# A new order of the calls on the four compute engines of a fused recurrent, routed and gated network

**Trace summary.** How to read it: one execution, slowest core, us unless ns; L and a number is a source line. 1 busy time by engine, 2 the same in 40 slices (tenths; PEclk the granted TensorE clock), 3 DMA queues, 4 the chain that set the end, 5 groups by cost and what they waited for, 6 DMA issues and landing times.

```text
span 189.7 us, 2901 instructions
## 1 busy us (share of the span) xinstructions
PE 173.7 (92%) x957; PEld 138.0 (73%) x957; DVE 144.8 (76%) x371; ACT 124.3 (65%) x207; POOL 69.9 (37%) x65
## 2 busy tenths in 40 slices
PE   7899999799869999999999999999899999799940
PEld 6455773589748888898788998787788876476930
DVE  0699999999999999899999966748723664972271
ACT  3896677964057698827887332678976587985720
POOL 1020003730124549355033236272538256572520
PEclk9999999999999999999999999999999999999996
DMA  4869402010000002000000000000001000101002
GB/s 117 260 187 426 207 2 83 16 41 3 0 0 0 5 0 55 0 3 0 0 0 2 3 0 0 0 3 0 2 0 57 3 2 0 55 0 55 0 3 59
DMA packets 6704, 7.83 MB, mean 41 GB/s; under 512 B 544, under 2 KB 5664, under 8 KB 6432
## 3 DMA queue, kind: packets, MB, share of 16 engines
q1 hardware_dynamic: 6688, 7.63, 12.2%
HBM read 6.58 MB, written 1.05 MB: 40 GB/s over the span
## 4 chain that ended last, share of the span: by engine, by line
PE 66%; DVE 22%; issue 6%; ACT 3%; POOL 1%; POOLq 0%; DVEq 0%; ACTq 0%
PE c_bank L1430 37%; DVE state L878 8%; PE y_bank L1335 7%; PE b_bank L1364 5%; DVE read L888 3%; PE b_bank L1359 3%; PE sum_bank L1430 2%; DVE stats L923 2%; PE rep_bank L1322 2%; PE c_bank L1266 2%; PE b_bank L1430 1%; PE b_bank L1391 1%; DVE direct L866 1%; PE y_bank L1342 1%; PE c_bank L1272 1%
## 5 line engine op out<-in xcount | busy, mean ns | idle before, releaser
L878 DVE TENSOR_TENSOR_SCAN state<-rep_bank,keep 128x256 f32<-128x256 f32 x62 | 38.5, 671 | 0.1
L347 POOL TENSOR_TENSOR rstd<-varied,power 128x4 f32<-128x4 f32 x15 | 15.7, 1045 | 56.9 <-DVE varied L937 56.8
L1335 PEld LDWEIGHTS y_bank<-attend_pack,read 128*128 128x128 f32 x256 | 32.0, 192 | 3.4 <-DVE read L888 1.8
L1335 PE MATMUL y_bank<-attend_pack,read 128*128 128x128 f32 x256 | 33.1, 276 | 0.4 <-DVE read L888 0.2
L591 ACT ACTIVATE hid<-c_bank,scales_pack 128x512 f32<-128x512 f32 x31 | 21.2, 685 | 0.0
L1430 PE MATMUL c_bank<-hid_even_high,hidden_rounded 128*128 128x512 f32 x64 | 19.7, 419 | 1.0 <-ACT gate L574 0.9
L356 POOL TENSOR_TENSOR hid_odd_low<-hid,hid_odd_high 128x512 fp32r<-128x512 f32 x12 | 16.1, 1350 | 9.5 <-ACT hid L591 9.5
L888 DVE TENSOR_TENSOR read<-state,query 128x512 f32<-128x512 f32 x28 | 18.8, 688 | 0.1
L585 ACT ACTIVATE hid_odd_high<-c_bank,scales_pack 128x512 fp32r<-128x512 f32 x16 | 11.1, 691 | 11.6 <-PE c_bank L1430 11.4
L1430 PE MATMUL c_bank<-hid_odd_low,hidden_rounded 128*128 128x512 f32 (+1 forms) x64 | 18.1, 391 | 0.4 <-DVE hid_odd_low L1033 0.4
L1430 PE MATMUL c_bank<-hid_even_low,hidden_rounded 128*128 128x512 f32 x64 | 18.4, 396 | 0.0
(11 more groups left out here) (195 smaller groups left out, 368.5 us busy)
## 6 DMA issues: line engine op xcount, KB each, us to landing
hidden_pack<-hidden SPq DMA_DIRECT2D x2, 1024.0 KB, 10.0
xt<-x_tok SPq DMA_DIRECT2D x4, 256.0 KB, 2.8
xT_lent<-x_chan SPq DMA_DIRECT2D x3, 256.0 KB, 4.8
mlp_pack<-mlp SPq DMA_DIRECT2D x1, 768.0 KB, 7.0
out<-xT_lent SPq DMA_DIRECT2D x3, 256.0 KB, 2.3
attend_pack<-attend SPq DMA_DIRECT2D x1, 640.0 KB, 4.6
metric_pack<-metric SPq DMA_DIRECT2D x1, 448.0 KB, 5.6
xT_lent<-x_chan SPq DMA_DIRECT2D x2, 128.0 KB, 2.7
```

The source lines that it names most:

```text
L347: nc.gpsimd.tensor_tensor(rstd[n][:], varied[n][:], power[:], ALU.pow).then_inc(ln_rstd[n], 1)
L878: ins = nc.vector.tensor_tensor_scan(state[:, e % STATES, at], rep_bank[e % 2][:, at], keep[:, a * T + s * SEQ:a * T + (s + 1) * SEQ], 0.0 ...
L1335: ins = nc.tensor.matmul(y1_bank[:, tile(j)], read[:, e % READS, tile(j)], out_w_rep_sb[:, e, :], start=(e == 0 and j == 0), stop=False, s ...
```

**Starting point.**

- time, median of 3 runs: 192.02 us (191.69 to 192.2)
- the profiled execution: time / span: 191.49 / 189.7 us
- granted TensorE clock, mean: 0.992
- TensorE matmuls busy: 173.7 us, 92%
- VectorE busy: 144.8 us, 76%
- ScalarE busy: 124.3 us, 65%
- GpSimd busy: 69.9 us, 37%
- chain that ended last: TensorE 66%, VectorE 22%, issue 6%, ScalarE 3%

**Computes.**

```python
x = layernorm(x + recurrence(x))   # k = sigmoid(x key_w.T + key_b); v, q = x vq_w.T
                                   # state_t = k_t * state_(t-1) + (1 - k_t) * v_t, per head 8 x 8
                                   # (q_t . state_t) out_w.T + out_b
x = layernorm(x + (x @ W[idx] + b[idx]))        # idx = argmax(log_softmax(logits) + gumbel(u))
x = layernorm(x + metric_attention(x))          # no softmax: (p M p.T) p per head, then mixer
h = silu(x @ w1.T * w1_s) * (x @ w2.T * w2_s)   # 128 -> 512
h = gelu(h @ h1.T * h1_s); h = gelu(h @ h2.T * h2_s)   # 512 -> 512, twice
x = layernorm(x + h @ w3.T * w3_s)              # 512 -> 128
```

**Modification.** The calls of the four compute engines stand in a new order; the calls themselves, their semaphores, shapes and buffers are the same, and the order of the DMA queue is too. Some 190 lines of the four lists move. The listing has the parts up to the middle of the kernel and the last group on ScalarE; the lists between them are reordered in the same manner, among them on TensorE `up_of(2, 0)` ahead of `gate_of(2, 0)` and `up_of(3, 1)` ahead of `gate_of(3, 1)`.

```diff
@@ GpSimd
     low_product(1, 0)
     low_product(1, 1)
-    inverse_std(1, 2)
     low_gelu(1, 1, 0)
+    centre_last(0)
+    attend_residual(3)
     low_gelu(1, 1, 1)
-    attend_residual(3)
+    low_gelu(1, 1, 2)
     inverse_std(2, 2)
-    low_gelu(1, 1, 2)
+    low_gelu(1, 2, 0)
     inverse_std(0, 3)
-    low_gelu(1, 2, 0)
     low_gelu(1, 2, 1)
-    centre_last(0)
     inverse_std(1, 3)
     low_product(2, 0)
     low_product(2, 1)
     inverse_std(3, 0)
...
@@ ScalarE, the first loads
+    first_value(0)
     cast_rows(0)
-    first_value(0)
     first_keep(0)
     first_value(1)
     first_high(0)
     first_high(1)
+    first_query()
     first_keep(1)
-    first_query()
     cast_rows(1)
     routing(0)
     routing(1)
...
@@ ScalarE, first and second group
+    routing(3)
+    projected(5)
+    projected(6)
+    copy_proj_metric()
+    high_values(1, 0)
     sum_low_halves(0)
     round_weights(0)
-    projected(5)
-    projected(6)
+    high_values(1, 1)
     projected(7)
-    high_values(1, 0)
-    high_values(1, 1)
+    projected(8)
     sum_low_halves(1)
-    projected(8)
     projected(9)
+    projected(10)
     norm_out(0, 0)
-    projected(10)
     move_x1(0)
-    copy_proj_metric()
     silu_table(1)
     projected(11)
+    sum_low_halves(2)
     high_values(2, 0)
-    sum_low_halves(2)
+    norm_out(1, 0)
     high_values(2, 1)
-    norm_out(1, 0)
     move_x2(0)
     move_heads(0)
     move_mixed(0)
     round_weights(1)
+    round_weights(2)
     norm_out(2, 0)
     high_x3(0)
     norm_out(0, 1)
     silu(0, 0)
     silu(0, 1)
     move_x1(1)
...
@@ ScalarE, last group
     whole_gelu(2, 2, 3)
     high_x3(3)
+    silu(3, 0)
     narrow_out(2)
-    silu(3, 0)
+    high_product(3, 0)
     silu(3, 1)
-    high_product(3, 0)
     silu(3, 2)
     high_product(3, 1)
     silu(3, 3)
...
     whole_gelu(3, 1, 1)
-    keep_residual(3)
     high_gelu(3, 1, 2)
     whole_gelu(3, 1, 2)
     high_gelu(3, 1, 3)
     whole_gelu(3, 1, 3)
+    keep_residual(3)
     high_gelu(3, 2, 0)
...
@@ VectorE
     scan(0, 2)
     read_state(0, 0)
     read_state(0, 1)
+    read_state(0, 2)
+    low_values(0, 1)
     scan(0, 3)
-    low_values(0, 1)
+    scan(0, 4)
+    read_state(0, 3)
+    scan(0, 5)
     route_on(0)
-    read_state(0, 2)
-    read_state(0, 3)
-    scan(0, 4)
-    scan(0, 5)
-    route_on(1)
     read_state(0, 4)
+    value_steps(1)
     read_state(0, 5)
     scan(0, 6)
     scan(0, 7)
     read_state(0, 6)
     read_state(0, 7)
-    value_steps(1)
+    route_on(1)
+    low_values(1, 0)
     route_on(2)
     direct_product(0)
+    low_values(1, 1)
     route_on(3)
-    low_values(1, 0)
-    low_values(1, 1)
+    scan(1, 0)
     norm_sum(0, 0)
     route_on(4)
     norm_stats(0, 0)
...
+    scan(1, 1)
     norm_shift(0, 0)
+    read_state(1, 0)
+    read_state(1, 1)
+    scan(1, 2)
     value_steps(2)
-    read_state(1, 0)
-    scan(1, 1)
-    scan(1, 2)
-    direct_product(1)
+    scan(1, 3)
     norm_sum(1, 0)
     norm_stats(1, 0)
     norm_moments(1, 0)
     norm_varied(1, 0)
-    scan(1, 3)
+    read_state(1, 3)
+    direct_product(1)
     norm_shift(1, 0)
-    read_state(1, 1)
     scan(1, 4)
+    read_state(1, 4)
     scan(1, 5)
-    read_state(1, 3)
+    low_values(2, 0)
     scan(1, 6)
-    read_state(1, 4)
     scan(1, 7)
     mask_gram(0)
     read_state(1, 6)
-    low_values(2, 0)
     read_state(1, 7)
+    scan(2, 0)
+    residual_of_metric(0)
+    read_state(2, 0)
     low_values(2, 1)
-    residual_of_metric(0)
-    scan(2, 0)
     norm_sum(2, 0)
     top_remainder()
     norm_stats(2, 0)
+    rounding_flag()
     norm_moments(2, 0)
-    rounding_flag()
     norm_varied(2, 0)
-    direct_product(2)
+    scan(2, 1)
+    norm_shift(2, 0)
     norm_sum(0, 1)
-    norm_shift(2, 0)
     norm_stats(0, 1)
-    read_state(2, 0)
     norm_moments(0, 1)
     norm_varied(0, 1)
-    scan(2, 1)
+    direct_product(2)
     low_x3(0)
     norm_shift(0, 1)
     read_state(2, 1)
     scan(2, 2)
+    value_steps(3)
+    product(0, 0)
+    product(0, 1)
     scan(2, 3)
-    product(0, 0)
     read_state(2, 3)
-    product(0, 1)
     norm_sum(1, 1)
-    norm_stats(1, 1)
-    norm_moments(1, 1)
-    norm_varied(1, 1)
     product(0, 2)
     product(0, 3)
+    norm_stats(1, 1)
+    low_product(0, 2)
+    norm_moments(1, 1)
+    low_product(0, 3)
+    norm_varied(1, 1)
+    low_values(3, 0)
     norm_shift(1, 1)
-    low_product(0, 2)
-    low_product(0, 3)
     scan(2, 4)
+    read_state(2, 4)
     scan(2, 5)
-    read_state(2, 4)
-    value_steps(3)
-    direct_product(3)
     scan(2, 6)
+    scan(2, 7)
+    scan(3, 0)
+    scan(3, 1)
     mask_gram(1)
     read_state(2, 6)
-    scan(2, 7)
     read_state(2, 7)
-    low_values(3, 0)
+    read_state(3, 0)
+    read_state(3, 1)
     residual_of_metric(1)
-    scan(3, 0)
+    scan(3, 2)
     low_gelu(0, 1, 3)
     norm_sum(2, 1)
     norm_stats(2, 1)
     norm_moments(2, 1)
-    read_state(3, 0)
-    scan(3, 1)
...
@@ TensorE
+        mix(0)
+        sum_query(2)
+        through_metric(0)
+        attend(1, 5)
         metric_out(0)
         attend(1, 6)
         attend(1, 7)
+        replicate(2, 2)
         attend_direct(1)
-        replicate(2, 2)
-        transposes(0, 2)
-        attend(2, 0)
 
     def with_weights(form):
         exact[0] = form
+        transposes(0, 2)
         replicate(2, 3)
+        attend(2, 0)
         gate_of(0, 0)
         gate_of(0, 1)
+        attend(2, 1)
         up_of(0, 0)
+        transposes(1, 0)
         up_of(0, 1)
-        transposes(1, 0)
-        replicate(2, 4)
-        attend(2, 1)
         gate_of(0, 2)
+        gate_of(0, 3)
         routed(1)
         up_of(0, 2)
+        sum_query(3)
+        up_of(0, 3)
         attend(2, 2)
-        up_of(0, 3)
-        gate_of(0, 3)
+        replicate(2, 4)
         attend(2, 3)
         replicate(2, 5)
-        sum_query(3)
         hidden(0, 1, 0)
+        hidden(0, 1, 1)
+        hidden(0, 1, 2)
         transposes(1, 1)
-        hidden(0, 1, 1)
-        heads_of(1)
         replicate(2, 6)
         attend(2, 4)
         replicate(2, 7)
-        gram_of(1)
-        hidden(0, 1, 2)
-        mix(1)
-        hidden(0, 1, 3)
-        through_metric(1)
+        heads_of(1)
         replicate(3, 0)
         attend(2, 5)
+        replicate(3, 1)
+        gram_of(1)
+        hidden(0, 1, 3)
+        mix(1)
+        replicate(3, 2)
+        attend(2, 6)
+        replicate(3, 3)
+        through_metric(1)
+        attend(2, 7)
         metric_out(1)
...
```

More of the change, by code:

```diff
@@ L416, in _ @@
             inverse_std(3, 0)
+            scale_last(0)
             low_gelu(2, 1, 0)
-            scale_last(0)
             low_gelu(2, 1, 1)
             low_gelu(2, 1, 2)
+            low_gelu(2, 2, 0)
             inverse_std(2, 3)
-            low_gelu(2, 2, 0)
             low_gelu(2, 2, 1)
-            inverse_std(3, 1)
             centre_last(1)
-            scale_last(1)
             low_product(3, 0)
             low_product(3, 1)
+            inverse_std(3, 1)
+            scale_last(1)
             inverse_std(3, 2)
@@ L660, in _ @@
             move_x1(1)
+            high_values(3, 0)
+            high_values(3, 1)
+            silu(0, 2)
             high_product(0, 0)
             high_product(0, 1)
-            silu(0, 2)
             silu(0, 3)
@@ L666, in _ @@
             high_product(0, 3)
+            keep_residual(0)
+            high_gelu(0, 1, 0)
+            whole_gelu(0, 1, 0)
             norm_out(1, 1)
             move_x2(1)
-            high_gelu(0, 1, 0)
-            whole_gelu(0, 1, 0)
+            high_gelu(0, 1, 1)
+            high_gelu(0, 1, 2)
+            whole_gelu(0, 1, 1)
             move_heads(1)
[L672 to L676, removed]
             move_mixed(1)
             whole_gelu(0, 1, 2)
-            round_weights(2)
             high_gelu(0, 1, 3)
             whole_gelu(0, 1, 3)
-            keep_residual(0)
             high_gelu(0, 2, 0)
@@ L693, in _ @@
             narrow_out(0)
+            move_x1(2)
             silu(1, 0)
             silu(1, 1)
-            move_x1(2)
-            high_product(1, 0)
             silu(1, 2)
             silu(1, 3)
+            high_product(1, 0)
             high_product(1, 1)
+            move_x2(2)
             high_product(1, 2)
             high_product(1, 3)
+            move_heads(2)
+            high_gelu(1, 1, 0)
+            whole_gelu(1, 1, 0)
             keep_residual(1)
[L704 to L707, removed]
             move_mixed(2)
             high_gelu(1, 1, 1)
+            high_gelu(1, 1, 2)
             whole_gelu(1, 1, 1)
-            high_gelu(1, 1, 2)
             whole_gelu(1, 1, 2)
@@ L714, in _ @@
             whole_gelu(1, 1, 3)
-            high_x3(2)
             high_gelu(1, 2, 0)
@@ L718, in _ @@
             high_gelu(1, 2, 1)
+            high_x3(2)
             whole_gelu(1, 2, 1)
-            move_x1(3)
             high_gelu(1, 2, 2)
@@ L723, in _ @@
             high_gelu(1, 2, 3)
```

(171 more changed lines are left out.)

14 lines of the change are left out of this document (5 added, 9 removed).

**After the run.** Change in run time: +1.3%.

| | before | new order |
|---|---|---|
| time, median | 191.72 us (189.76 to 192.2, 6 runs) | 194.94 us (193.22 to 197.03, 6 runs) |
| ratio | | 1.0128, 95% interval 1.0086 to 1.017 |
| predicted | | 191.2 us (189.6 to 192.7) |
| the same kernel, measured again | 191.94 us (17 runs) | 194.2 us (193.65 to 194.58, 6 runs), ratio 1.0113, interval 1.0083 to 1.0142 |

The account below looks back on a forecast made before the run. VectorE was taken as nearly full to about 56 us, with TensorE the limit from there; only idle time could change. 192.02 - 0.3 (front) - 0.3 (last group) - 0.2 (middle) = 191.2 us, range 189.6 to 192.7.

Parts of the forecast that it names:

- The middle: Swaps in the middle of the kernel, where TensorE is full: 0.2 us gained.
- the only limit from 56 us on: Up to about 56 us VectorE is almost never idle; from there TensorE is the limit.
- The counter-case: Full stretch: fourth-group attends and scans moved ahead make TensorE wait; three waits 194.0 us, one 192.1 us; slower 0.20.
- The front: Ahead of low_x3(0): VectorE has the same calls in both orders; no large gain, 0.3 us at most.
- The four us that the prediction had read: The four us before TensorE starts on the gated layers, with 1.66 us idle, the source of the front's gain.
- The scan that was to cover the power: Ahead of the gated layers: a scan on VectorE now covers the power on GpSimd; part of 0.3 us at most.
- The last group: silu(3, 0) ahead of narrow_out(2): silu maybe over 1 us earlier, gate_of(3, 1) waits for narrow_out(2); 0.3 us gained.
- the 0.94 us wait ahead of the first hidden product: TensorE's wait at 163.26 us in the last group, of which 0.3 us was counted as gained.
- That a load does not wait for the input: ScalarE, last group: silu's table load runs before its input is ready, under narrow(2) and gate_of(3, 0).

**Why the prediction was wrong.**

The main cause of the slower time is the new order of the middle, where the recurrences of the last two groups stand beside the dense layers of the first two. With the new front kept, the kernel took 192.93 us with the old middle and the new tail, and 194.35 us with the new middle and the old tail; with both parts old it took 192.84 us and with both new 194.2 us, against 191.94 and 191.68 us of the kernel before beside them. The middle is 1.4 to 1.5 of the 2.3 us of the second measurement. It is not the clock: among the runs with a mean granted clock of 0.984 or more, the two kernels with the old middle took 192.6 us each and the two with the new middle 193.7 and 193.9 us.

**The middle, forecast as 0.2 us gained: this is the step that failed.** The prediction said itself that only idle time can change, and put a gain of 0.2 us on a stretch in which TensorE is full. In the kernel before, TensorE was busy for all of the 75.04 us from the first gated matmul to `up_of(2, 1)`, where the tail begins. There was nothing to gain there, only something to lose. And it took TensorE for the only limit from 56 us on, but up to about 105 us VectorE was almost as full: from 56 to 106 us of the kernel before it was busy for 47.9 of 50 us (the window has length, then busy us of TensorE, its weight loads, VectorE, ScalarE and GpSimd):

```profile
56.00:106.00 50.00, 50.00 (x291) 42.15 (x292) 47.88 (x110) 36.82 (x62) 21.38 (x16) 1.00 0.02 6
```
 In the profiles the new middle costs 1.09 us with the new tail and 1.17 us with the old one, and TensorE's idle time grows by 1.08 and 1.17 us. Two waits make up nearly all of it, 0.98 and 1.11 us. First the two of the whole new order, then the second one of the new middle with the old tail:

```profile
93.01 0.50 PE L1322 MATMUL rep_bank<-dvalue_second,rep_r 128*128 128x512 f32 x1 [0.67 <-DVE state L878]
...
134.08 0.50 PE L1430 MATMUL c_bank<-x3T_high,mlp_rounded 128*128 128x512 f32 x1 [0.31 <-ACT gate L612]
```

```profile
130.98 1.13 PE L1364 MATMUL b_bank<-passed_w,x1T 128*128 128x128 f32 x8 [0.44 <-ACT x1T L541]
```

The wait for a scan of VectorE is 0.67 us in both. The second wait is for ScalarE, where the middle meets the tail. In the whole new order `up_of(2, 0)` no longer stands behind `narrow(1)`, and `gate_of(2, 1)` waits 0.31 us for the copy of the narrow product. With the old tail `up_of(2, 0)` is back, but `routed(3)` waits 0.44 us for the copy of the transposes ahead of it, where the old order has `hidden(1, 2, 3)` between the two. The kernels with the old middle have none of these waits.

Why the scan is late is open. VectorE has gaps in the new order that it had not before (the times in brackets are the idle time just before):

```profile
69.42 0.16 DVE L943 SCALAR_TENSOR_TENSOR shift<-moments,rstd 128x4 f32<-128x4 f32 x1 [0.90 <-POOL rstd L347]
...
73.17 4.76 DVE L878 TENSOR_TENSOR_SCAN state<-rep_bank,keep 128x256 f32<-128x256 f32 x8 [0.46 <-PE rep_bank L1322]
...
81.53 0.42 DVE L1009 TENSOR_TENSOR through<-b_bank,metric_pack 128x256 f32<-128x256 f32 x1 [0.88 <-PE b_bank L1406]
```

`norm_shift(1, 1)` waits for the power on GpSimd; in the old order two products stood between it and the call that feeds the power, in the new one a single subtraction of 0.69 us. Then a scan waits for its replicate, and `residual_of_metric(1)` for a product of TensorE, a wait that was 0.7 us before. In the 20 us from 66, VectorE is idle for 2.56 us against 1.39 us before. But this does not explain the wait. Behind the same new front, VectorE is idle for 2.6 to 2.8 us from the first gated matmul to 86 us with either middle, and the old middle has no wait for a scan. No run took one of these gaps away.

**The counter-case named one of the waits, and its 194.0 us met the measured time by luck.** The prediction named, as the way to a slower time, scans and attends of the fourth group that move ahead and make TensorE wait for VectorE, at 192.1 us for one wait and 194.0 us for three. Behind the front there is one such wait in the middle, of 0.67 us where the prediction reckoned with 0.94 us. The rest of the loss is for the most part a wait for ScalarE and the front. Nor can the wait be taken away by moving the call: with `scan(3, 3)` and `scan(3, 4)` and their replicates put back behind `low_x3(1)` and `transposes(2, 0)`, the kernel took 194.59 us, and the wait of 0.67 us came 4.5 us later. With a hidden product between `heads_of(3)` and `gram_of(3)` besides, the wait of 0.68 us there was exchanged for one of about 0.7 us on the hidden product's operand, and the kernel took 195.69 us.

**The front, forecast as 0.3 us gained: 0.55 us lost.** VectorE has the same calls ahead of `low_x3(0)` in both orders, as said, but not the same idle time. In the windows of the kernel before it is idle for 0.57 us between 10 and 56 us, and in the new order for 1.42 us between 10 and 57 us:

```profile
10.00:57.00 47.00, 42.01 (x248) 31.15 (x248) 45.58 (x115) 34.69 (x53) 10.44 (x9) 1.00 0.27 97
```

0.38 us of that is the wait for `routed(0)`, whose weights load later since the routing steps come later (31.14 against 29.85 us), and 0.31 us one for the power on GpSimd in `norm_shift(1, 0)`. TensorE's idle time in the front grows by the whole 0.55 us, from 5.28 to 5.83 us. The four us that the prediction had read give back 0.15 of their 1.66 us. The scan that was to cover the power there does not help TensorE, whose wait for ScalarE's norm just ahead of the gated layers was 1.30 us and is 1.40 us. Equal work ahead of a call is not an equal time for it. In the time, the front cannot be priced by itself. Ahead of the old lists the new front costs 0.9 us (192.84 against 191.94 us). Ahead of the new lists it costs 0.1 us (194.2 us, and 194.07 us with the old front put back), since the old front was short again (48.53 us against 48.41), but the new lists behind it took 1.34 us longer than behind their own front, 0.90 us of it in one wait for ScalarE at the seam.

**The last group, forecast as 0.3 us gained: right in its mechanism.** With `silu(3, 0)` ahead of `narrow_out(2)` the silu started 0.04 us after the last matmul of its input, 1.51 us before, so it did come over 1 us earlier. `gate_of(3, 1)` then waited 0.43 us for `narrow_out(2)`, a wait of 0.37 us for the silu ahead of `gate_of(3, 2)` was gone, and the 0.94 us wait ahead of the first hidden product became 0.41 us. That is 0.47 us less idle time of TensorE. The tail as a whole, which has other swaps too, is 0.24 us shorter behind the old middle and 0.32 us behind the new one, since a wait of 0.68 us behind `heads_of(3)` has taken the place of one of 0.47 us ahead of it. That a load does not wait for the input holds, though the row of 165.81 us belongs to the next product: the load of 164.72 us began while the last two matmuls of its own input were still to come.

```profile
165.09 0.89 PE L1430 MATMUL c_bank<-hid_even_low,hidden_rounded 128*128 128x512 f32 x2
```

The table load was 1.28 us again and the silu came 0.14 us after it, when its input was there. The Trainium skill, "ScalarE: Activation LUTs", section "What ACT_TABLE_LOAD costs", gives 1283 ns for the load, which the trace confirms, and 1380 ns more for a drain; in the kernel before the load stood at 158.04 us, right behind the activation that ended at 158.03, and the next activation at 159.34 us, so this case shows 1.30 us for the whole switch and no such drain.

**The clock, which the prediction left out.** Beyond the middle and the front, the new order's first execution had TensorE at 1.2 GHz (granted clock 0.50) for 3.4 us from 58.3 us, right after 2.5 us of which it was busy for 1.52 us:

```profile
58.00:59.00 1.00, 1.00 (x8) 0.96 (x7) 0.96 (x5) 0.59 (x1) 0.62 (x1) 0.68 0.00 0
59.00:60.00 1.00, 1.00 (x5) 0.97 (x5) 1.00 (x3) 0.39 (x1) 0.38 (x1) 0.50 0.00 0
```

Its second profiled execution had no such stretch, and lost the 0.55 and 1.27 us all the same; six matmuls put into the idle time before it left both stages as they were, at 48.96 and 127.69 us. The four us ahead of its gated layers were as thin, 2.49 us busy, so such a stretch does not bring the fall every time. So the clock is not the main cause. It adds something: of the second measurement's six runs, the three with a mean clock of 0.978 to 0.981 took 194.4 to 194.58 us, and the three with 0.986 or 0.987 took 193.65 to 194.0 us. Such runs are more frequent with the new front: over all kernels measured, 27 of 60 runs with the new front have a mean clock under 0.984, and 5 of 51 with the old one, none of them among the six with the new lists behind it. In the profiles, four of the eight executions with the new front have a stretch of half clock between 54 and 62 us and two have one between 34 and 40 us; neither of the two with the old front has one in those places. Which call of the new front does it is open; with six matmuls put into the idle time one of six runs was below 0.984.

**What to carry to other kernels.**

An engine without idle time is not the only limit when a second one is busy for over 95% of the same stretch; for a reordering, compare the idle time of both, and look for the calls that used to cover a wait for a third engine. A stretch in which the limiting engine has no idle time can lose by a new order and gain nothing. A wait in the trace of an order is not a cost that can be taken away by moving the call that waits: of two such moves neither made this kernel faster, and a new wait of 0.7 us in the tail had only taken the place of another. What found the loss was to cut the lists of all engines at common points and run the old and the new parts in all four pairings.

**What the runs showed of the hardware.**

Up to the first replicate the eight profiled executions with the new front have the same calls in the same order on every engine, and yet that replicate began between 7.32 and 9.60 us. In the latest of them x landed 0.65 us later than in the kernel before (first matmul on it at 4.71 against 4.06 us), TensorE was idle for 0.78 us, and two passes of 512 columns took 1.91 us, where the kernel before has 1.02 us for them:

```profile
7.40 1.91 PE L1279 MATMUL y_bank<-xT_lent,keys_pack 128*128 128x512 f32 x2
```

The durations say half clock there, though the granted clock of the window from 6 to 10 us reads 1.00. That the record of it begins only with the first rise is a guess. The Trainium skill, "TensorE: Matmul & The Clock Gate", section "Part 1: The HAM clock gate (the "warmup" mystery)", says that the number of matmuls at the low clock varies from run to run of one kernel; the traces here agree, with the query projection of the same order at 1.91 us in one execution and 1.02 us in the next. A comparison of two single profiles of this kernel can thus be off by 2 us in the first 10 us, with no difference in the code up to there.
